# Two-layer graph network, layer 0: half of the scatters moved from the edge stage to the node stage

## Chip, cores, metric

One core of one Trainium2 chip runs the whole program in one launch. The metric is the time of one launch in device microseconds (us); the time of a kernel is the median of several runs.

## What is computed

50000 nodes with 96 features, 25000 edges from `src` to `dst`, sorted by `dst` (its density falls toward high nodes: it is 50000 times the square of a uniform number). All is fp32. Two residual layers:

```python
h = relu(layernorm(x))
msg  = relu(h[src] + edge_attr_96 @ W_edge.T + b_edge)
aggr = segment_sum(msg, dst)                        # one row for each node
x = x + relu(((1 + eps) * h + aggr) @ W1.T + b1) @ W2.T + b2
h = relu(layernorm(x))
x = x + layer1(h, src, dst, edge_attr_4)            # unchanged by the edit
```

Layer 1 is of the same build with batch norms: a node product, an edge feature product of the four edge attributes (its first part, `ef`, is computed beside layer 0), a message product and another segment sum.

## The kernel before

The node table `x` stays in SBUF as 394 tiles of 128 nodes by 96 (`k.R`). Work is cut into groups of four tiles: 49 groups of 512 edges (`EG`), 98 groups of 512 nodes (`NG`). The edges are taken from the highest `dst` down. The program is a chain of stages, each a block of hand-written streams for the five engines with semaphores, at whose end all engines meet: `edge_phase_0`, `node_phase`, layer 1's edge stage, `final_phase`.

**edge_phase_0.** Each engine runs through steps; what a step does for a group lags by its depth in the pipeline. For a group, GpSimd gathers 512 rows of x by `src` from HBM with four indirect DMAs (L331). VectorE takes layernorm statistics of these and of eight node tiles (L408, L410), ScalarE forms h (L478). TensorE adds the edge product and, by a product with the identity, h (L514, L515), and ScalarE's relu makes the message (L471). VectorE compares the `dst` of 128 edges with those of the 256 of their pair of tiles (L419, `S`); TensorE's product S by message (L531, `tot`) then has in each row the sum over all edges of the pair of tiles with the same `dst`. So that a node is added once, VectorE counts equal `dst` at earlier rows (L447, four passes whose output is junk) and turns the scatter index of every later row of a node to a dump row (L451 to L455). GpSimd scatters `tot` with an accumulating indirect DMA for each tile (L345), two tiles together as a **pair**; since read and write of two pairs on one row must not cross, a pair waits until the pair before has landed. The table of sums, `agg0`, is zeroed by 32 DMAs ahead of the first scatter. Beside it run the edge features for layer 1 (L521, L485, L401), and mean and rstd of each node are kept (L398, L399).

**node_phase.** For each node group SP loads the sums (L595); GpSimd subtracts the mean from x and, after VectorE's scaling (L719), adds the sums (L628, L623); TensorE transposes (L752) and multiplies with W1 and W2 (L758, L745), ScalarE copies and applies relu between (L658, L663), VectorE adds to x (L691) and takes the statistics (L702, L727) of the next layernorm, which ScalarE and others apply (L651, L617, L714); h1 is stored (L591). SP also zeroes layer 1's sums here (L597). GpSimd issues no DMA in this stage.

**Layer 1** scatters 34 groups beside its gathers and leaves 24 pairs to run beside `final_phase`, whose blocks of nodes are taken from the highest down and are loaded once a table says that the pairs that reach them have landed (L790, L1266). It has no edit.

## Time and profile before

| | us |
|---|---|
| median of 3 runs | 2067.05 |
| lowest, highest | 2063.82, 2069.45 |
| the profiled execution, its own time | 2070.41 |
| its span, first to last instruction | 2068.4 |
| busy in the span: TensorE, VectorE, ScalarE, GpSimd | 1432.0, 1039.6, 675.9, 1443.4 |
| granted TensorE clock, mean | 0.718 |

The profile names engines PE (TensorE matmul), PEld (its weight loads), DVE (VectorE), ACT (ScalarE), POOL (GpSimd). Times start at the first instruction. An indirect DMA on POOL is busy while GpSimd writes its descriptors; the transfer goes on behind it. In brackets stands the idle time of the engine before an instruction and what ended it. Busy shares over the span mix four stages with different limits, so the stages are read one by one. TensorE's clock is a share of 2.4 GHz: 0.50 is 1.2 GHz.

### The profile page before, as it was taken

Reading aid. Unit: us, or ns where it says so; the run is one execution under the profiler, and the core shown is the slowest. Engines: PE = TensorE matmul, PEld = TensorE weight load, DVE = VectorE, ACT = ScalarE, POOL = GpSimd, SP = SyncE. Lnnn points to the kernel's source line nnn. Section 1 sums busy time; section 2 is a strip of 40 time slices with the busy share of each in tenths; the row PEclk is TensorE's granted clock in tenths of the full one; section 3 lists DMA queues with packets and bytes.
Section 4 is the critical chain, followed back from the end, with each engine's and each line's share of the span. In section 5 each row is a group of like instructions: output and inputs, shape, how many; then the busy total and the mean of one; then the engine's idle time right before and its main releaser. Section 6 shows DMA issues by size and latency. Waiting matters only on the chain. (4 is left out here: it accounts for less than half of the span.)

```text
span 2068.4 us, 30143 instructions
## 1 busy us (share of the span) xinstructions
PE 1432.0 (69%) x7082; PEld 1112.0 (54%) x7082; DVE 1039.6 (50%) x4071; ACT 675.9 (33%) x1524; POOL 1443.4 (70%) x1291
## 2 busy tenths in 40 slices
PE   1876667766666268888848888888665556867981
PEld 0655555555555245555536777777543344547981
DVE  3455545555554169999933444444465552212430
ACT  1222222222222048888834444444200001112430
POOL 4488888888887577777563777777877787763333
PEclk9975555555555579999957888888766666766995
DMA  8754554555454255555444666666566653327982
GB/s 310 261 110 101 107 109 107 111 110 109 99 110 87 26 158 193 199 191 199 167 144 126 152 152 155 153 155 153 124 159 144 150 128 73 84 46 194 312 259 37
DMA packets 211617, 298.29 MB, mean 144 GB/s; under 512 B 82980, under 2 KB 146084, under 8 KB 211528
## 3 DMA queue, kind: packets, MB, share of 16 engines
q1 hardware_dynamic: 129208, 229.62, 35.0%
q0 software_dynamic: 75264, 48.33, 17.7%
q10 hardware_dynamic: 7056, 19.27, 2.5%
q8 instruction: 41, 0.67, 0.1%
q14 instruction: 48, 0.39, 0.1%
HBM read 171.26 MB, written 125.84 MB: 144 GB/s over the span
## 5 line engine op out<-in xcount | busy, mean ns | idle before, releaser
L345 POOL DMA_INDIRECT agg<-e_tot,e_scatter_idx x196 | 315.7, 1611 | 111.3 <-issue 59.2
L790 POOL DMA_INDIRECT agg<-layer_tot,all_scatter_row x144 | 232.9, 1617 | 83.9 <-issue 42.4
L331 POOL DMA_INDIRECT e_xs<-in_x,e_gather_idx x196 | 219.0, 1117 | 76.4 <-issue 40.6
L514 PE MATMUL e_ps_pre<-layer_w_e,e_eaT 97*128 97x96 f32 x392 | 129.2, 433 | 203.8 <-ACT e_h L478 178.7
L937 POOL DMA_INDIRECT e_h_src<-h,all_src_row x196 | 191.5, 977 | 65.3 <-issue 60.5
L937 POOL DMA_INDIRECT e_h_dst<-h,all_dst_row x196 | 188.3, 961 | 59.7 <-issue 56.1
L514 PEld LDWEIGHTS e_ps_pre<-layer_w_e,e_eaT 97*128 97x128 f32 x392 | 104.9, 328 | 217.8 <-ACT e_h L478 164.2
L531 PEld LDWEIGHTS e_ps_tot<-e_msg,e_same_dst 128*128 128x128 f32 x784 | 171.0, 330 | 75.7 <-issue 68.5
L531 PE MATMUL e_ps_tot<-e_msg,e_same_dst 128*128 128x96 f32 x784 | 182.5, 427 | 3.8 <-DVE e_same_dst L419 3.8
L1167 PE MATMUL e_ps_u<-all_w_node,layer_hold 97*128 97x96 f32 x784 | 134.0, 326 | 71.7 <-DVE layer_hold L993 71.0
L1155 PE MATMUL e_ps_tot<-e_msg,e_same_dst 128*128 128x97 f32 x784 | 167.0, 393 | 22.5 <-issue 22.5
L993 DVE SCALAR_TENSOR_TENSOR layer_hold<-e_ps_u,layer_hold 128x384 f32<-128x384 f32 (+1 forms) x99 | 54.6, 552 | 252.8 <-ACT layer_hold L1091 252.8
L1167 PEld LDWEIGHTS e_ps_u<-all_w_node,layer_hold 97*128 97x128 f32 x784 | 121.8, 234 | 99.6 <-issue 98.5
L1155 PEld LDWEIGHTS e_ps_tot<-e_msg,e_same_dst 128*128 128x128 f32 x784 | 158.1, 304 | 29.0 <-issue 28.8
L745 PEld LDWEIGHTS n_ps_w<-layer_w,n_r1T 97*128 97x128 f32 x784 | 95.4, 191 | 132.8 <-ACT n_r1T L663 116.1
L790 POOL DMA_INDIRECT agg<-layer_hold,all_scatter_row x52 | 80.9, 1556 | 108.0 <-DMA agg<-layer_hold,all_scatter_row 87.9
L428 DVE COPY e_scatter_idx<-all_scatter_row 128x4 int32 (+1 forms) x49 | 8.3, 170 | 290.3 <-DMA agg<-e_tot,e_scatter_idx 290.3
L745 PE MATMUL n_ps_w<-layer_w,n_r1T 97*128 97x96 f32 x784 | 110.2, 284 | 51.8 <-ACT n_r1T L663 51.8
L623 POOL TENSOR_TENSOR n_agg<-n_h,n_agg 128x384 f32<-128x384 f32 x98 | 98.2, 1002 | 59.5 <-DVE n_h L719 58.4
L488 ACT ACTIVATE e_std<-e_var,all_ln_eps 128x12 f32<-128x12 f32 x49 | 14.9, 303 | 378.4 <-DVE e_var L439 378.3
L515 PE MATMUL e_ps_pre<-e_h,all_ident 128*128 128x96 f32 x392 | 124.3, 421 | 0.0
L1306 DVE TENSOR_TENSOR all_x<-f_ps_o,all_x 128x384 f32<-128x384 f32 x98 | 54.7, 558 | 135.3 <-PE f_ps_o L1350 135.3
(162 smaller groups left out, 3250.3 us busy)
## 6 DMA issues: line engine op xcount, KB each, us to landing
e_dst_row<-in_dst_row SPq DMA_DIRECT2D x98, 256.0 KB, 3.3
agg<-n_zero SPq DMA_DIRECT2D x49, 388.0 KB, 3.0
f_agg<-agg SPq DMA_DIRECT2D x49, 388.0 KB, 4.9
agg<-e_zero SPq DMA_DIRECT2D x32, 591.0 KB, 9.1
all_x<-in_x SPq DMA_DIRECT2D x49, 384.0 KB, 3.6
n_agg<-agg SPq DMA_DIRECT2D x98, 192.0 KB, 2.5
h<-n_h SPq DMA_DIRECT2D x98, 192.0 KB, 1.9
layer_hold<-h SPq DMA_DIRECT2D x98, 192.0 KB, 3.0
```

Source lines behind the costliest of these rows:

```text
L331: pool.indirect_dma_start(out=xs[:, s, j, :], out_offset=None, in_=xrows, in_offset=bass.IndirectOffsetOnAxis(ap=gidx[:, s, j:j + 1], axis ...
L345: pool.indirect_dma_start(out=aggrows, out_offset=bass.IndirectOffsetOnAxis(ap=sidx[:, t.slot(6), j:j + 1], axis=0), in_=tot[:, t.slot(6), ...
L514: T.matmul(ps_pre[s][:, j, :], eaT[:, s, j * P:(j + 1) * P], k.w_e0[:, :], start=True, stop=False)
L515: last = T.matmul(ps_pre[s][:, j, :], k.ident[:, :], h[:, s, j, :], start=False, stop=True)
L531: last = T.matmul(ps_tot[s][:, j, :], S[:, s, i, (j % 2) * P:(j % 2 + 1) * P], msg[:, s, i, :], start=(u == 0), stop=(u == 1))
L623: pool.tensor_tensor(agg[:, s, :, :], h0[:, t.slot(2), :, :], agg[:, s, :, :], ALU.add).then_inc(hh_made, 1)
L745: last = T.matmul(ps_2[s][:, j, :], r1T[:, s, j * P:(j + 1) * P], k.w2[:, :], start=True, stop=True)
L790: pool.indirect_dma_start(out=aggrows, out_offset=bass.IndirectOffsetOnAxis(ap=k.scatter_row[:, g * G + j:g * G + j + 1], axis=0), in_=tot ...
L937: pool.indirect_dma_start(out=to[:, s, j, :], out_offset=None, in_=hrows, in_offset=bass.IndirectOffsetOnAxis(ap=row[:, g * G + j:g * G + ...
L1155: last = T.matmul(ps_tot[:, j, :], S[:, s, i, (j % 2) * P:(j % 2 + 1) * P], msg[:, s, i, :], start=(u == 0), stop=(u == 1))
L1167: last = T.matmul(ps_u[:, j, :], h1T[:, u % 2, j * P:(j + 1) * P], k.w_node[:, :], start=True, stop=True)
L1306: V.tensor_tensor(k.R[:, tiles(of), :], ps_o[g % 2][:, :, :], k.R[:, tiles(of), :], ALU.add).then_inc(y_made, 1)
```

## The change

The groups of edges get classes. 26 groups (the odd ones from 3 to 47, and 12, 24, 36) are `LIVE0`: scattered beside the gathers, four steps behind. Groups 0, 1, 2 are `KEPT0`: their `tot` stays in SBUF and is scattered after the live ones. 19 others are `SPILLED0`: `tot` is stored to HBM (`tots`). The last 40 pairs (group 48 and the spilled) are issued by GpSimd in `node_phase`, which loads `tots` back in four slots; each is counted in `pairs_done`.

The edge stage also computes h0 = relu(layernorm(x)) of all nodes on ScalarE, eight tiles a step, and stores it to HBM; `node_phase` loads it. It builds a table `need0` of the pair that each block of nodes has to wait for. Layer 1's sums are zeroed here, one DMA a step from step 8 on. h is added by VectorE rather than by TensorE. The message has a 97th column, a weight that falls by 1.7 with the row's rank; a row of `tot` whose 97th column exceeds 2.55 times its own weight is a later row of its node, which replaces the four passes. Node means, index copies and one or two steps of lag are gone, and all loops are written out. `node_phase` takes blocks of two groups (49) from the highest down; sums and h0 are joined by VectorE (ScalarE first copies h0 to PSUM), which also copies the transposed tiles; ScalarE applies the whole next layernorm and issues the h1 store.

The diff, cut to its core:

```diff
+TAIL_LAG = 4
+LIVE0 = tuple(sorted(set(range(3, EG - 1, 2)) | {12, 24, 36}))
+KEPT0 = (0, 1, 2)
+SPILLED0 = tuple(g for g in range(EG - 1) if g not in LIVE0 and g not in KEPT0)
+ORDER0 = LIVE0 + KEPT0 + (EG - 1,) + SPILLED0
+FIRST_TAIL0 = 2 * (len(LIVE0) + len(KEPT0))
+PAIRS = 2 * EG
+NB = NG // 2
+BLOCK = 2 * W
+TOTS = 4
...
+def scatter_pair0(pool, k, scattered, table, order, tot_of, at):
+    g, pair = order[at // 2], at % 2
+    if at:
+        for u in range(2):
+            pool.wait_ge(scattered[u], 16 * at)
+        settle_waits(pool, k.pool_mark)
+    for u in range(2):
+        j = 2 * pair + u
+        pool.indirect_dma_start(out=table, out_offset=bass.IndirectOffsetOnAxis(ap=k.scatter_row[:, g * G + j:g * G + j + 1], axis=0),
+                                in_=tot_of(g)[:, j, :], in_offset=None, compute_op=ALU.add).then_inc(scattered[u], 16)
...
+                for t in range(EG + 4):
+                    if 1 <= t <= 6:
+                        zeros("agg0", 4 + (t - 1) * (ZN - 4) // 6, 4 + t * (ZN - 4) // 6, agg0_zeroed)
+                    if 8 <= t < 8 + ZN1:
+                        zeros("agg1", t - 8, t - 7, agg1_zeroed)
+                    if t == 8:
+                        sp.dma_start(d["h1"][:, NT:TILES, :], zero[:, 0:(TILES - NT) * C].rearrange("p (t c) -> p t c", c=C)).then_inc(agg1_zeroed, 16)
...
+                    g = at(t, 3)
+                    if g is not None:
+                        sp.wait_ge(h0_made, g + 1)
+                        sp.dma_start(d["h0"][:, tiles(2 * g, 2 * G), :], h0[:, g % 2, :, :]).then_inc(h0_out[g % 2], 16)
...
+                for t in range(EG + TAIL_LAG):
                     for half in range(2):
-                        if t.live(6):
-                            for j in (2 * half, 2 * half + 1):
-                                scatter(t, j)
-                        if t.live(0):
+                        if at(t, TAIL_LAG) in LIVE0:
+                            scatter(t - TAIL_LAG, half)
+                        if t < EG:
                             for j in (2 * half, 2 * half + 1):
                                 gather(t, j)
-                steps(pool, step)
-                for u in range(2):
-                    pool.wait_ge(scattered[u], pairs_landed(EG))
+                for g in KEPT0:
+                    for pair in range(2):
+                        scatter(g, pair)
...
+                        V.tensor_tensor(h[:, s, :, :], ps_pre[s][:, :, :], h[:, s, :, :], ALU.add).then_inc(sum_made, 1)
...
-                            last = V.scalar_tensor_tensor(junk[:, j, 0:n], dr[:, s, at:at + n], k.dst_f[:, span(g * G + j, 1)],
-                                                          first[:, j % 2, 0:n], ALU.is_equal, ALU.mult, accum_out=earlier[:, s, j:j + 1])
...
+                        V.tensor_tensor(dup[:, s, :], ps_tot[s][:, :, C], first_limit[:, :], ALU.is_gt).then_inc(dup_made, 1)
...
+                        A.copy(tot0_of(k, g), ps_tot[g % 2][:, :, 0:C]).then_inc(tot_out, 1)
+                    g = at(t, 1)
+                        act.wait_ge(ef_made, g + 1)
+                    n = at(t, 2)
+                        nodes(n, range(G))
+                        act.wait_ge(var_made, g + 1)
+                    g = at(t, 2)
+                        act.wait_ge(sum_made, g + 1)
+                            act.wait_ge(tot_made, g - 1)
+                        A.activation(msg[:, g % 2, :, 0:C], h[:, g % 2, :, :], ACT.Relu).then_inc(msg_made, 1)
+                        nodes(g, range(G, 2 * G)).then_inc(h0_made, 1)
...
-                            T.matmul(ps_pre[s][:, j, :], eaT[:, s, j * P:(j + 1) * P], k.w_e0[:, :], start=True, stop=False)
-                            last = T.matmul(ps_pre[s][:, j, :], k.ident[:, :], h[:, s, j, :], start=False, stop=True)
+                            last = T.matmul(ps_pre[s][:, j, :], eaT[:, s, j * P:(j + 1) * P], k.w_e0[:, :], start=True, stop=True)
...
+                for q in range(NB):
+                    b = NB - 1 - q
+                    if q >= D:
+                        sp.wait_ge(h_made, 2 * (q - D) + 2)
+                    sp.dma_start(h0[:, q % D, :, :], d["h0"][:, tiles(2 * b, 2 * G), :]).then_inc(h0_in[q % D], 16)
+                    if q >= D:
+                        sp.wait_ge(T_made, 2 * (q - D) + 2)
+                    turns = sp.value_load(k.need0[0:1, b:b + 1], min_val=1, max_val=PAIRS + 1)
+                    sp.wait_ge(pairs_done, turns)
+                    sp.dma_start(agg[:, q % D, :, :], d["agg0"][:, tiles(2 * b, 2 * G), :]).then_inc(agg_in[q % D], 16)
...
-                        pool.tensor_tensor(agg[:, s, :, :], h0[:, t.slot(2), :, :], agg[:, s, :, :], ALU.add).then_inc(hh_made, 1)
...
+                for i in range(TOTS):
+                    tots_load(i)
+                for where in range(FIRST_TAIL0, PAIRS):
+                    g = ORDER0[where // 2]
+                    if g in SPILLED0 and where % 2 == 0:
+                        i = SPILLED0.index(g)
+                        pool.wait_ge(tots_in[i % TOTS], landed(i // TOTS))
+                    scatter_pair0(pool, k, k.scattered0, aggrows, ORDER0, tot_of, where)
+                    pool.sem_inc(pairs_done, 1 + where if where == FIRST_TAIL0 else 1)
+                    if g in SPILLED0 and where % 2 == 0:
+                        i = SPILLED0.index(g) + TOTS - 1
+                        if TOTS <= i < len(SPILLED0):
+                            tots_load(i)
+                for u in range(2):
+                    pool.wait_ge(k.scattered0[u], 16 * PAIRS)
+                pool.sem_inc(pairs_done, 1)
...
+                        A.copy(ps_h[n % 2][:, :, :], h0[:, q % D, n % 2 * G:(n % 2 + 1) * G, :]).then_inc(h_made, 1)
...
+                        V.scalar_tensor_tensor(part, ps_h[n % 2][:, :, :], k.one_eps[:, :], part, ALU.mult, ALU.add).then_inc(hh_made, 1)
...
+                        V.tensor_copy(hhT[:, n % 2, :], ps_T[n % 2][:, :]).then_inc(hhT_made, 1)
```

GpSimd in the steady part of `edge_phase_0`, by the issue orders; two steps of before, then one live step and one with gathers alone of the change (`agg` rows are scatters, `e_xs` rows gathers):

```order
L345 DMA agg<-e_tot,e_scatter_idx 50432x96
L331 DMA e_xs<-in_x,e_gather_idx 128x96 x2
L337 REGISTER_ALU
L343 ISA [waits e0_sidx_made,e0_tot_out]
L345 DMA agg<-e_tot,e_scatter_idx 50432x96 [waits e0_scattered0,e0_scattered1]
L345 DMA agg<-e_tot,e_scatter_idx 50432x96
L328 REGISTER_ALU
L329 REGISTER_ALU [waits e0_gidx_made]
L331 DMA e_xs<-in_x,e_gather_idx 128x96 [waits e0_h_made]
L331 DMA e_xs<-in_x,e_gather_idx 128x96
L343 ISA
L345 DMA agg<-e_tot,e_scatter_idx 50432x96 [waits e0_scattered0,e0_scattered1]
```

```order
L391 DMA e_xs<-in_x,all_src_row 128x96 x2
L391 DMA e_xs<-in_x,all_src_row 128x96 [waits e0_h_made]
L391 DMA e_xs<-in_x,all_src_row 128x96 x3
L224 DMA agg<-layer_tot,all_scatter_row 50432x96 [waits layer0_scattered01,layer0_scattered00,e0_tot_out,e0_srow_made]
L224 DMA agg<-layer_tot,all_scatter_row 50432x96
L391 DMA e_xs<-in_x,all_src_row 128x96 [waits e0_h_made]
L391 DMA e_xs<-in_x,all_src_row 128x96
L224 DMA agg<-layer_tot,all_scatter_row 50432x96 [waits layer0_scattered00,layer0_scattered01]
L224 DMA agg<-layer_tot,all_scatter_row 50432x96
```

Of two steps' eight scatters four are left; the gathers are the same.

GpSimd from the end of `edge_phase_0` (L248 before, L306 in the change) into `node_phase` (from the wait at the barrier on):

```order
L345 DMA agg<-e_tot,e_scatter_idx 50432x96 [waits e0_scattered1,e0_scattered0,e0_tot_out,e0_sidx_made]
L345 DMA agg<-e_tot,e_scatter_idx 50432x96
L345 DMA agg<-e_tot,e_scatter_idx 50432x96 [waits e0_scattered0,e0_scattered1]
L345 DMA agg<-e_tot,e_scatter_idx 50432x96
L248 UNCONDITIONAL_BRANCH [waits e0_scattered1,e0_scattered0]
L604 UNCONDITIONAL_BRANCH [waits barrier_Pool_Activation_PE_DVE_SP_gather]
L609 MEMSET n_zero 128x776
L628 TENSOR_TENSOR n_h<-all_x,layer_mean 128x384 [waits n0_hh_made] x2
L623 TENSOR_TENSOR n_agg<-n_h,n_agg 128x384 [waits n0_agg_in0,n0_h0_made]
```

```order
L224 DMA agg<-layer_kept,all_scatter_row 50432x96 [waits layer0_scattered01,layer0_scattered00,e0_tot_out,e0_srow_made]
L224 DMA agg<-layer_kept,all_scatter_row 50432x96
L224 DMA agg<-layer_kept,all_scatter_row 50432x96 [waits layer0_scattered00,layer0_scattered01]
L224 DMA agg<-layer_kept,all_scatter_row 50432x96
L306 UNCONDITIONAL_BRANCH
L705 UNCONDITIONAL_BRANCH [waits barrier_Pool_Activation_PE_DVE_SP_gather]
L712 DMA n_tots<-tots 128x384 x4
L224 DMA agg<-layer_tot,all_scatter_row 50432x96 [waits layer0_scattered00,layer0_scattered01]
L224 DMA agg<-layer_tot,all_scatter_row 50432x96
L224 DMA agg<-layer_tot,all_scatter_row 50432x96 [waits layer0_scattered00,layer0_scattered01]
L224 DMA agg<-layer_tot,all_scatter_row 50432x96
L224 DMA agg<-n_tots,all_scatter_row 50432x96 [waits layer0_scattered01,n0_tots_in0,layer0_scattered00]
```

The kept groups are scattered ahead of the barrier, the others behind it, where the additions to the sums were.

ScalarE, one steady step of `edge_phase_0`:

```order
L471 ACTIVATE e_msg<-e_ps_pre 128x384 [waits e0_tot_made,e0_pre_made]
L478 ACTIVATE e_h<-e_xs,e_nbias,e_rstd 128x96 [waits e0_pre_made,e0_nb_made]
L478 ACTIVATE e_h<-e_xs,e_nbias,e_rstd 128x96 x3
L485 ACTIVATE e_efT<-e_ps_ef,all_b_ef 96x512 [waits e0_ef_out0,e0_efst_made,e0_ef_made]
L488 ACTIVATE e_std<-e_var,all_ln_eps 128x12 [waits e0_rs_made,e0_var_made]
L495 COPY e_tot<-e_ps_tot 128x384 [waits e0_scattered1,e0_scattered0,e0_tot_made]
L471 ACTIVATE e_msg<-e_ps_pre 128x384 [waits e0_tot_made,e0_pre_made]
```

```order
L556 ACTIVATE e_h<-e_xs,e_nbias,e_rstd 128x96 [waits e0_msg_made,e0_nb_made]
L556 ACTIVATE e_h<-e_xs,e_nbias,e_rstd 128x96 x3
L562 COPY layer_tot<-e_ps_tot 128x384 [waits e0_spilled0,e0_tot_made]
L570 ACTIVATE e_efT<-e_ps_ef,all_b_ef 96x512 [waits e0_ef_out0,e0_efst_made,e0_ef_made]
L543 ACTIVATE e_h<-all_x,e_nbias,e_rstd 128x96 [waits e0_h0_out1]
L543 ACTIVATE e_h<-all_x,e_nbias,e_rstd 128x96 x3
L578 ACTIVATE e_std<-e_var,all_ln_eps 128x12 [waits e0_var_made]
L584 ACTIVATE e_msg<-e_h 128x4x96 [waits e0_tot_made,e0_sum_made]
L543 ACTIVATE e_h<-all_x,e_nbias,e_rstd 128x96 x4
```

The message now comes behind the edge features, four activations of h0 and the root; the other four of h0 stand behind it. TensorE's sums, one step later, wait for `e0_msg_made`, and in its queue the edge projection and the edge feature product (L632) follow them.

## Rows read from the trace of the kernel before

**Rows 1.** The windows view: busy us (instructions) of each engine in four stretches, TensorE's clock, DMA.

```profile
200.00:640.00 440.00, 304.43 (x1107) 239.74 (x1107) 229.57 (x1271) 103.71 (x261) 360.48 (x262) 0.50 0.50 108
760.00:1020.00 260.00, 209.61 (x1210) 135.98 (x1209) 254.18 (x1121) 209.61 (x518) 184.54 (x261) 1.00 0.59 195
1875.00:2000.00 125.00, 124.58 (x1068) 124.17 (x1067) 49.14 (x89) 52.16 (x89) 43.53 (x28) 0.93 0.95 292
40.00:60.00 20.00, 12.07 (x40) 8.54 (x40) 11.35 (x67) 4.71 (x12) 3.80 (x4) 1.00 1.03 397
```

**Rows 2.** GpSimd's timeline, one steady step of the edge stage: start, length, idle before.

```profile
300.31 1.63 POOL L345 DMA_INDIRECT agg<-e_tot,e_scatter_idx  x1 [0.30 <-issue]
...
304.12 1.02 POOL L331 DMA_INDIRECT e_xs<-in_x,e_gather_idx  x1 [0.30 <-issue]
...
313.66 1.65 POOL L345 DMA_INDIRECT agg<-e_tot,e_scatter_idx  x1 [0.31 <-issue]
```

**Rows 3.** GpSimd's timeline: pairs at the edge stage's end, and in the last stage.

```profile
719.10 1.56 POOL L345 DMA_INDIRECT agg<-e_tot,e_scatter_idx  x1 [2.68 <-issue]
...
724.93 1.56 POOL L345 DMA_INDIRECT agg<-e_tot,e_scatter_idx  x1 [2.41 <-DMA agg<-e_tot,e_scatter_idx]
...
1902.94 1.56 POOL L790 DMA_INDIRECT agg<-layer_hold,all_scatter_row  x1 [4.76 <-DMA agg<-layer_tot,all_scatter_row]
...
1992.39 1.55 POOL L790 DMA_INDIRECT agg<-layer_hold,all_scatter_row  x1 [7.05 <-issue]
```

**Rows 4.** The timeline, all engines: the first instructions of layer 0's node stage and layer 1.

```profile
732.21 0.91 DVE L670 MEMSET n_r1T<- 1x1024 f32 x1 [25.59 <-PEq L248]
...
1042.40 0.13 POOL L925 IOTA e_turn_i<- 98x1 int32 x1 [3.88 <-POOLq L577]
```

**Rows 5.** GpSimd's timeline, its first scatter.

```profile
76.92 1.63 POOL L345 DMA_INDIRECT agg<-e_tot,e_scatter_idx  x1 [23.96 <-DMA agg<-e_zero]
```

**Rows 6.** TensorE's timeline, one steady step of the edge stage.

```profile
311.31 0.74 PE L514 MATMUL e_ps_pre<-layer_w_e,e_eaT 97*128 97x96 f32 x2 [4.80 <-ACT e_h L478]
...
314.96 2.02 PE L521 MATMUL e_ps_ef<-e_ea4T,all_w_ef 4*96 4x512 f32 x2
316.91 3.73 PE L531 MATMUL e_ps_tot<-e_msg,e_same_dst 128*128 128x96 f32 x16
```

**Rows 7.** ScalarE's timeline, the same step.

```profile
311.16 0.67 ACT L485 ACTIVATE e_efT<-e_ps_ef,all_b_ef 96x512 f32<-96x512 f32 x1
319.93 0.30 ACT L488 ACTIVATE e_std<-e_var,all_ln_eps 128x12 f32<-128x12 f32 x1 [8.10 <-DVE e_var L439]
...
320.50 0.49 ACT L471 ACTIVATE e_msg<-e_ps_pre 128x384 f32<-128x384 f32 x1
322.61 1.54 ACT L478 ACTIVATE e_h<-e_xs,e_nbias,e_rstd 128x96 f32<-128x96 f32 x4 [1.62 <-DVE e_nbias L397]
```

**Rows 8.** VectorE's timeline in the node stage; then one line's group, 1100 to 1700 us.

```profile
1002.07 0.52 DVE L691 TENSOR_TENSOR all_x<-n_ps_w,all_x 128x384 f32 x1
...
1002.74 0.74 DVE L702 BATCH_NORM_STATS2 n_bn<-all_x 128x6 f32 x4
1003.40 0.65 DVE L709 SCALAR_TENSOR_TENSOR n_nbias<-n_mean_var,n_rstd 128x4 f32<-128x4 f32 x1
...
1004.32 0.55 DVE L719 SCALAR_TENSOR_TENSOR n_h<-n_h,layer_rstd 128x384 f32<-128x384 f32 x1
...
1005.08 0.52 DVE L691 TENSOR_TENSOR all_x<-n_ps_w,all_x 128x384 f32 x1
...
L1055 DVE COPY e_h_dstT<-e_ps_dT 96x512 f32<-96x512 f32 x35 | 23.8, 679 | 70.9 <-PE e_ps_dT L1148 70.9
```

**Rows 9.** The timeline: a gather beside VectorE's comparison.

```profile
325.26 1.78 POOL L331 DMA_INDIRECT e_xs<-in_x,e_gather_idx  x1 [0.30 <-DMA agg<-e_tot,e_scatter_idx]
...
325.32 1.12 DVE L419 TENSOR_SCALAR e_same_dst<-e_dst_row,all_dst_f 128x256 f32<-128x256 int32 x4
```

More of the change, by code:

```diff
@@ L183, in per_tile, with runs, tot0_of @@
     return a.rearrange("p (t o) -> p t o", o=1).broadcast_to([P, a.shape[1], C])
+TAIL_LAG = 4
[8 more added lines that the diff above has]
+TOTS = 4
+FIRST_RATIO = 1.7
+FIRST_LIMIT = 2.55
+assert sorted(ORDER0) == list(range(EG))
+def runs(order):
+    out, i = [], 0
+    while i < len(order):
+        n, step = 1, max(1, order[i + 1] - order[i]) if i + 1 < len(order) else 1
+        while i + n < len(order) and order[i + n] - order[i + n - 1] == step:
+            n += 1
+        out.append((order[i], step, n))
+        i += n
+    return out
+def scatter_pair0(pool, k, scattered, table, order, tot_of, at):
[8 more added lines that the diff above has]
+                                in_=tot_of(g)[:, j, :], in_offset=None, compute_op=ALU.add).then_inc(scattered[u], 16)
+def tot0_of(k, g):
+    if g in KEPT0:
+        return k.kept0[:, KEPT0.index(g), :, :]
+    return k.tot0[:, g % 2, :, :]
 def edge_phase_0(nc, d, k):
@@ L463, in _ @@
                 act.wait_ge(const_in, 16 * 10)
[L464 to L476 removed]
+                act.wait_ge(rank_made, 1)
@@ new lines, in nodes @@
+                def nodes(g, js):
+                    for j in js:
+                        last = A.activation(h0[:, g % 2, j, :], k.R[:, g * 2 * G + j, :], ACT.Relu,
+                                            bias=nb[:, g % 2, G + j:G + j + 1], scale=rs[:, g % 2, G + j:G + j + 1])
+                    return last
+                for t in range(STEPS):
+                    g = at(t, 2)
+                    if g is not None:
+                        s = g % 2
+                        act.wait_ge(nb_made, g + 1)
+                        if g >= 2:
+                            act.wait_ge(msg_made, g - 1)
@@ L489, in step @@
-                    if t.live(5):
-                        g, s = t.group(5), t.slot(5)
-                        act.wait_ge(tot_made, done(g))
-                        if t.again(5):
-                            for u in range(2):
-                                act.wait_ge(scattered[u], pairs_landed(g - 1))
-                        A.copy(tot[:, s, :, :], ps_tot[s][:, :, :]).then_inc(tot_out, 1)
-                steps(act, step)
+                    g = at(t, 3)
+                    if g is not None:
+                        act.wait_ge(tot_made, g + 1)
+                        slot_free(g)
+                        A.copy(tot0_of(k, g), ps_tot[g % 2][:, :, 0:C]).then_inc(tot_out, 1)
@@ new lines, in apply @@
+                def apply(n):
+                    if live(n) is not None:
+                        q, g = n // 2, x_group(n)
+                        if n % 2 == 0:
+                            act.wait_ge(nb_made, q + 1)
+                            if q >= 3:
+                                act.wait_ge(h1_out[q % 3], landed(q // 3 - 1))
+                        for j in range(G):
+                            i = n % 2 * G + j
+                            last = A.activation(h1[:, q % 3, i, :], k.R[:, g * G + j, :], ACT.Relu, bias=nb[:, q % 2, i:i + 1], scale=rs[:, q % 2, i:i + 1])
+                        last.then_inc(h1_made, 1)
```

702 lines of the change are left out of this document (366 added, 336 removed).

## Prediction

> **What bounds the kernel now.** I read the windows first [rows 1]: in layer 0's edge stage (200 to 640 us) GpSimd shows 360 of 440 us busy with indirect DMAs alone, TensorE 304, VectorE 230, ScalarE 104, the DMA engines half. The 0.3 us between two of GpSimd's DMAs is issue time, so its queue is full. GpSimd's timeline of one steady step [rows 2] gives the price: from 300.31 to the same scatter of the next step, 313.66, pass 13.35 us, four scatters of about 1.6 us, four gathers of 1.0 and more, 0.3 after each. The stage is descriptor-bound, and half of the descriptors are gathers, half scatters.
>
> A pair of scatters waits for the landing of the pair before. GpSimd's timeline prices that [rows 3]: 5.83 us from pair to pair at the end of this stage, with nothing beside (719.10 to 724.93), and (1992.39 − 1902.94) / 10 = 8.9 in the last stage, which has such a tail already, beside matmuls and transfers at 292 GB/s and a DMA share of 0.95 [rows 1, 3]. The ends of the stages [rows 4]: when the node stage begins, VectorE has been idle for 25.59 us, for the last pairs. It begins at 732.2 and ends at 1042.4: 310.2 us in which GpSimd scatters nothing, and VectorE is busy 254 of 260 us [rows 1]. So two stages with different limits stand one behind the other, and the change moves scatters from one to the other. Whatever follows 1042.4 has no edit; I carry it over unchanged.
>
> **Start.** The first scatter waits for the zeroing of the sums, 76.92 [rows 5]. It now needs three gathered groups more than that, and h0 stores lie ahead of it too: about 2.7 MB more at the 397 GB/s of this stretch [rows 1], 7 us, and 3 us for the tables that the new stage builds. First scatter at 87; bounds 77 (all hidden) and 97 (twice that).
>
> **Edge stage, GpSimd.** 26 groups are scattered beside the gathers instead of all. A live step costs it 13.35 us as now [rows 2], a step of gathers alone 4 × 1.0 + 4 × 0.3 = 5.2, up to 8 if each met VectorE's comparison (below). Over the 45 steps from group 3 to group 47, 26 live and 19 not: (26 × 13.35 + 19 × 5.2) / 45 = 9.9 us a step.
>
> **Edge stage, the compute loop.** That is low enough for another chain to decide. The orders show it: TensorE's sums wait for this step's message, and behind them in its queue stand the projection of the edges and the edge feature product; ScalarE then has to copy the edge features, do the second half of h0, the square root and the next message. Priced by rows at the clock that this stage is granted, 0.50 [rows 1]: sums 3.73; projection 1.8, half of the 3.65 from 311.31 to 314.96, since the identity products in between are gone; edge features 1.95 to the next start [rows 6]; copy 0.67, root 0.30, message 0.49, four activations of h0 1.54 as for the four of h [rows 7]; 0.2 for handovers: **10.7 us**. Removed work (identity products, junk passes, index copies, node statistics) is at nothing beyond this: VectorE had slack, 230 of 440. The eight activations of h0 cost ScalarE 3.1 us a step, half of them in the loop. No row shows a loop of this shape: below lies GpSimd's 9.9, above the step of before, 13.35. I take 10.7, as its terms are rows.
>
> DMA: a step moves 108 GB/s × 13.35 us = 1.44 MB now; it gains 0.38 (h0) and 0.59 (zeroing of layer 1's sums), and loses about 0.15 of scatters: 2.25 MB in 10.7 us, 210 GB/s. The engines' share was 0.50 × 13.35 = 6.7 us and gains 1 MB at 397 GB/s, 2.5 us, less some 0.7 for the scatters: about 0.8 of the step. The cover is thin: see rival C.
>
> End of this stage: 87 + 44 × 10.7 = 558; three times (groups 11 to 13, 23 to 25, 35 to 37) three live groups stand in a row, 3 × 13.35 on GpSimd against 3 × 10.7, 8 us each, of which gathers issued ahead take most: 9 us in all (bounds 0 and 24). Then eight pairs with nothing beside them (group 47's two and the six of the kept groups), 7 starts 5.83 apart and 7.3 from the last start to the next stage (724.93 to 732.21) [rows 3, 4], 48: **615** in place of 732, minus 117. The kept pairs stay ahead of the barrier, so of 46 deferred pairs 40 lie in the node stage.
>
> **Node stage.** What VectorE does per block of two groups, by its rows [rows 8], each less the 0.08 us by which the next starts before the recorded end (1002.74 + 0.74 against 1003.40): statistics 2 × 0.66, sum with h0 2 × 0.47 as for the same form now, addition to x 2 × 0.44, the copy of the transposed sums, now its own, 2 × 0.60 (0.68 in the later stage that has it), and variance, reciprocal and bias in seven small operations, about 1.3: 5.6, with waits **6.0 us**; today two groups take 6.0 too (1002.07 to 1005.08 is one). Bounds 5.6 and 6.6. ScalarE and TensorE, each 210 of 260 us busy now [rows 1], stay below: the one only trades this copy for one of h0, the other keeps its products. 12 us to the first, 49 × 6.0 = 294, 15 of drain, 4 of barrier: **325** against 310, plus 15. The zeroing is gone from here, but it was not on the path.
>
> GpSimd's 40 pairs run beside it: 233 us at 5.83, 356 at 8.9 [rows 3]. Blocks load and store 1.15 MB per 6 us, 190 GB/s, as today's groups do with their zeroing (195), and the pairs come on top, some 240: between the two, 7 I take. The last block needs the last pair, at 8 + 39 × 7 + 3 = 284, while VectorE comes to that block at 300. Hidden, by little.
>
> **Sum:** −117 + 15 = −102. From the profiled execution's 2070.4 that is **1968**. The median of the runs is 3.4 below this execution, which lies just above their spread (2063.82 to 2069.45); I leave the number as it is. Its own range, from the start (±10), the node stage (±15) and 0.4 us either way in the loop (±18), taken as independent: 1943 to 1993.
>
> **Rivals.**
> (A) **TensorE gets the full clock in the edge stage.** It works 9.3 us of each 13.35 at a stretch (311.31 to 316.91 + 3.73), after a pause of 4.80, and still is granted 0.50 [rows 1, 6]; this speaks for half clock, but the pause shrinks to 3.2 us. At double clock, its 7.5 us become 3.7, and GpSimd's 9.9 binds: 87 + 44 × 9.9 + 9 + 48 = 580, so 1933; with a clock that goes up and down, between. The Trainium skill (TensorE: Matmul & The Clock Gate, What's actually happening) says that the default is throttled and that activity releases the throttle; by that rule this case would have it at full clock already, and the rows contradict it. 18%.
> (B) **The tail becomes the bound of the node stage.** At 8.9 us a pair [rows 3]: 8 + 39 × 8.9 + 3 = 358, plus the last block and the drain 21 and the barrier 4 = 383, 58 more than forecast: 2026. For it: this stage's DMA share is already 0.59 without scatters [rows 1]. Against: the share next to the 8.9 was 0.95. It starts to cost above 7.4 us a pair; in the middle, 2000. 14%.
> (C) **Transfers stretch the edge step.** Three live groups in a row need six pairs in three steps; at 8.9 a pair they take 53 us where 32 pass, three times over; and gathers queue behind them on GpSimd. With a share over 0.8 the step goes to about 12: 44 × 1.3 = 57 more, 2025. 12%.
> (D) **Slower than before: VectorE holds back GpSimd's descriptors in the node stage.** A gather takes 1.02 us, and 1.78 when VectorE's comparison over 128x256 runs beside it [rows 2, 9]; VectorE is busy there for nearly all the time. If each scatter were held so, twice 1.6 us more, a pair at 8.9 becomes 12.1, and the stage 8 + 39 × 12.1 + 28 = 508, plus 198 instead of 15: 2151. It decides from 10.0 us a pair, (310 + 117 − 36) / 39, where the node stage outgrows what the edge stage saved. Against: in the last stage scatters take 1.56 beside VectorE's additions, as they do alone [rows 3]. The Trainium skill (SBUF — State Buffer, SBUF: two separate sides) says that descriptors of a GpSimd DMA wait while VectorE holds the port that both share. It is so by the gather row; whether VectorE's operations of the node stage hold it is what no row shows. 4%.
> (E) **The change does more than its barrier lets it in my reading:** the kept pairs beside the node stage, 35 us less, 1933. The order has them ahead of the barrier. 2%.
>
> **How the numbers follow.** Forecast 50%, A 18, B 14, C 12, D 4, E 2. The range leaves out D, the lower half of A and the ends of B and C: 1912 to 2045. Within 0.3% of 2067 (what a measurement can tell from none) lies nothing but the way from B to D, 2%; D is slower, 4%; the rest, 94%, is faster.
>
> **What would show it.** The first scatter near 87; from 200 to 500 us the first scatters of two live groups that are two steps apart 21.4 us from each other, TensorE's clock there 0.50, and GpSimd idle for a good part of the gather steps (A: 19.8 us, clock above 0.50, GpSimd never idle; C: 24, its idle time ended by landings). The node stage begins at 615 and takes 325; VectorE over 90% busy; the last pair lands over 15 us before VectorE's last addition (B: the aggregate load of the last blocks waits for pairs, 8 to 9 us apart; D: scatters over 2 us each). Layer 1 takes 1026 us as before. Wrong in kind would be a node stage with TensorE at 0.50 for most of it, or a layer 1 that changes by over 10 us, of which I count nothing.

## The result, and the profile after

| | before | changed |
|---|---|---|
| median of 4 runs, us | 2067.45 | 1952.59 |
| lowest to highest | 2063.82 to 2069.45 | 1948.06 to 1958.18 |
| profiled execution, span | 2070.4, 2068.4 | 1953.5, 1951.7 |

The ratio is 0.9448 (95% interval 0.9419 to 0.9476): 5.5% faster, 115 us. The forecast was 1968, with 1943 to 1993 for its own case.

The ends of the stages first, against [rows 4, 5]: GpSimd's first scatter, the first pair of group 47, the first instruction of the node stage and of layer 1.

```profile
85.42 1.65 POOL L224 DMA_INDIRECT agg<-layer_tot,all_scatter_row  x1 [25.89 <-issue]
...
556.32 1.56 POOL L224 DMA_INDIRECT agg<-layer_tot,all_scatter_row  x1 [9.90 <-issue]
...
604.55 0.91 DVE L785 MEMSET n_r1T<- 1x1024 f32 x1 [44.75 <-PEq L306]
...
925.84 0.12 POOL L1056 IOTA e_turn_i<- 98x1 int32 x1 [34.24 <-POOLq L688]
```

The node stage begins at 604.5 instead of 732.2 (615 was forecast), takes 321.3 us instead of 310.2 (325), and layer 1 takes 1951.7 − 925.8 = 1025.9, as before (1026.0).

The windows in the middle of the two stages (busy us and instructions of TensorE, its weight loads, VectorE, ScalarE and GpSimd, then TensorE's granted clock, the DMA share and GB/s), against [rows 1]:

```profile
200.00:500.00 300.00, 197.94 (x715) 151.90 (x716) 155.66 (x784) 168.31 (x442) 212.64 (x177) 0.51 0.74 214
640.00:870.00 230.00, 192.91 (x1141) 138.04 (x1139) 223.01 (x858) 211.38 (x531) 107.05 (x78) 1.00 0.86 235
```

TensorE, VectorE and ScalarE now work about alike in the edge stage, none over two thirds of the time, GpSimd 213 of 300 us, and the transfers take three quarters. With 0.3 us of issue before each of its 177 DMAs GpSimd comes to 266 of 300 us, so it is idle only for a ninth of the time, and not for a good part of the gather steps as forecast. In the node stage VectorE is busy 223 of 230 us.

One common step of the edge stage, TensorE's timeline and then ScalarE's. A step runs from one message to the next, and each engine waits in turn for the one before: this is the loop of the forecast. L613 are the sums, L624 the projection, L632 the edge features; L570 copies these, L543 is h0, L578 the root, L584 the message:

```profile
125.65 3.70 PE L613 MATMUL e_ps_tot<-e_msg,e_same_dst 128*128 128x97 f32 x16 [2.86 <-issue]
129.15 1.91 PE L624 MATMUL e_ps_pre<-layer_w_e,e_eaT 97*128 97x96 f32 x8
130.99 2.02 PE L632 MATMUL e_ps_ef<-e_ea4T,all_w_ef 4*96 4x512 f32 x2
135.87 1.35 PE L613 MATMUL e_ps_tot<-e_msg,e_same_dst 128*128 128x97 f32 x5 [2.86 <-issue]
...
133.04 0.68 ACT L570 ACTIVATE e_efT<-e_ps_ef,all_b_ef 96x512 f32<-96x512 f32 x1 [3.17 <-PE e_ps_ef L632]
133.63 1.53 ACT L543 ACTIVATE e_h<-all_x,e_nbias,e_rstd 128x96 f32<-128x96 f32 x4
135.06 0.29 ACT L578 ACTIVATE e_std<-e_var,all_ln_eps 128x12 f32<-128x12 f32 x1
135.25 0.51 ACT L584 ACTIVATE e_msg<-e_h 128x384 f32<-128x384 f32 x1
```

From start to start: 3.50 and 1.84 on TensorE, 2.05 from its edge features to ScalarE's copy of them, 0.59, 1.43, 0.19 on ScalarE, 0.62 to the next sums: 10.22 us. 30 of the 48 distances from message to message are within 0.03 us of 10.21. GpSimd's timeline over two such steps, the first scatter of a live group's first pair, of its second pair and of the next live group's first pair:

```profile
126.72 1.62 POOL L224 DMA_INDIRECT agg<-layer_tot,all_scatter_row  x1 [0.34 <-issue]
...
134.43 1.62 POOL L224 DMA_INDIRECT agg<-layer_tot,all_scatter_row  x1 [1.60 <-DMA agg<-layer_tot,all_scatter_row]
...
146.31 1.63 POOL L224 DMA_INDIRECT agg<-layer_tot,all_scatter_row  x1 [0.75 <-issue]
```

19.6 us from live group to live group. From 200 to 500 us the twelve distances of this kind run from 17.9 to 21.9 us, median 19.8: GpSimd makes up between the rows of three what it lost in them, so its distances are no measure of the loop. 21.4 was the forecast's sign and 19.8 that of rival A, but the granted clock stayed at 0.51. The second pair comes 7.7 us after the first, 1.60 us of it waiting for the first pair to land, which the two gathers between them no longer hide. In the kernel before, two gathers lay between pairs too, 6.4 or about 7.2 us apart (300.31 to 306.73, and 320.12 to 327.35 with a gather of 1.78 us in between), without such a wait.

A row of three live groups (11 to 13) looks otherwise. There GpSimd waits ahead of a second pair, ScalarE ahead of the copy of the sums and VectorE ahead of its statistics:

```profile
191.65 1.62 POOL L224 DMA_INDIRECT agg<-layer_tot,all_scatter_row  x1 [2.71 <-issue]
...
196.83 0.48 ACT L562 COPY layer_tot<-e_ps_tot 128x384 f32<-128x384 f32 x1 [7.13 <-DMA agg<-layer_tot,all_scatter_row]
...
199.76 0.74 DVE L493 BATCH_NORM_STATS2 e_bn<-e_xs 128x6 f32<-128x96 f32 x4 [10.19 <-DMA e_xs<-in_x,all_src_row]
```

ScalarE's copy of the sums stands 7.13 us until the scatter of the group two before has landed and freed its slot, and VectorE stands 10.19 us for gathered rows. The steps here last 15.5 and 13.3 us. With all three rows of this kind, the 470.9 us from first scatter to group 47's (85.42 to 556.32) are 44 × 10.21 = 449 and 22 more.

The end of the node stage: the first tail pair, the last one, the load of the last block's sums on SP's queue, and VectorE's first instruction on it.

```profile
607.37 1.66 POOL L224 DMA_INDIRECT agg<-layer_tot,all_scatter_row  x1 [0.30 <-issue]
...
888.19 1.55 POOL L224 DMA_INDIRECT agg<-n_tots,all_scatter_row  x1 [2.35 <-DMA agg<-n_tots,all_scatter_row]
...
893.29 0.32 SPq L701 DMA_DIRECT2D n_agg<-agg  x1
896.46 0.62 DVE L808 SCALAR_TENSOR_TENSOR n_agg<-n_ps_h,all_one_eps,n_agg 128x384 f32<-128x384 f32 x1 [17.53 <-DMA n_agg<-agg]
```

(888.19 − 607.37) / 39 = 7.20 us a pair. VectorE has nothing to do for 17.53 us, since the last block needs the last pair.

### The profile page after: what moved, and what is told of

Same layout as the page of the kernel before. It is cut to its first block and busy times, and to the rows that moved or that the text cites. A ratio compares the mean times of both kernels' runs of the same rounds, so it can differ in the third digit from the quotient of the medians.

```text
span 1951.7 us, 24300 instructions
## 1 busy us (share of the span) xinstructions
PE 1326.8 (68%) x6694; PEld 1031.8 (53%) x6694; DVE 954.1 (49%) x3312; ACT 834.9 (43%) x1966; POOL 1212.0 (62%) x1016
## 3 DMA queue, kind: packets, MB, share of 16 engines
q0 software_dynamic: 76480, 52.07, 19.6%
## 5 line engine op out<-in xcount | busy, mean ns | idle before, releaser
L613 PEld LDWEIGHTS e_ps_tot<-e_msg,e_same_dst 128*128 128x128 f32 x784 | 170.9, 330 | 244.8 <-issue 244.8
L613 PE MATMUL e_ps_tot<-e_msg,e_same_dst 128*128 128x97 f32 x784 | 181.4, 423 | 170.2 <-issue 164.4
L921 POOL DMA_INDIRECT agg<-layer_tot,all_scatter_row x144 | 233.3, 1620 | 85.5 <-issue 42.7
L224 POOL DMA_INDIRECT agg<-layer_tot,all_scatter_row x108 | 173.5, 1606 | 130.7 <-issue 88.8
L391 POOL DMA_INDIRECT e_xs<-in_x,all_src_row x196 | 191.4, 976 | 80.8 <-issue 54.6
L224 POOL DMA_INDIRECT agg<-n_tots,all_scatter_row x76 | 118.8, 1563 | 142.8 <-DMA agg<-n_tots,all_scatter_row 120.5
L1286 PE MATMUL e_ps_tot<-e_msg,e_same_dst 128*128 128x97 f32 x784 | 165.3, 390 | 23.0 <-issue 23.0
L762 ACT ACTIVATE n_h<-all_x,n_nbias,n_rstd 128x96 f32<-128x96 f32 x392 | 149.7, 456 | 0.5 <-ACT n_h L762 0.5
L543 ACT ACTIVATE e_h<-all_x,e_nbias,e_rstd 128x96 f32<-128x96 f32 x392 | 149.7, 454 | 0.0
L1216 ACT COPY layer_hold<-e_ps_hT 96x512 f32<-96x512 f32 x98 | 57.0, 582 | 192.0 <-PE e_ps_hT L1306 190.2
L1186 DVE COPY e_h_dstT<-e_ps_dT 96x512 f32<-96x512 f32 x49 | 33.4, 682 | 176.6 <-PE e_ps_dT L1279 176.6
L493 DVE BATCH_NORM_STATS2 e_bn<-e_xs 128x6 f32<-128x96 f32 x196 | 36.0, 246 | 157.5 <-DMA e_xs<-in_x,all_src_row 157.5
L1454 ACT COPY f_aggT<-f_ps_T 97x512 f32<-97x512 f32 x98 | 57.5, 587 | 127.8 <-PE f_ps_T L1473 127.8
```

The costliest lines, as they stand in the source:

```text
L224: pool.indirect_dma_start(out=table, out_offset=bass.IndirectOffsetOnAxis(ap=k.scatter_row[:, g * G + j:g * G + j + 1], axis=0), in_=tot_o ...
L391: pool.indirect_dma_start(out=xs[:, g % 4, j, :], out_offset=None, in_=xrows, in_offset=bass.IndirectOffsetOnAxis(ap=k.src_row[:, g * G + ...
L543: last = A.activation(h0[:, g % 2, j, :], k.R[:, g * 2 * G + j, :], ACT.Relu, bias=nb[:, g % 2, G + j:G + j + 1], scale=rs[:, g % 2, G + j ...
L613: last = T.matmul(ps_tot[s][:, j, :], S[:, s, i, (j % 2) * P:(j % 2 + 1) * P], msg[:, s, i, :], start=(u == 0), stop=(u == 1))
L762: last = A.activation(h1[:, q % 3, i, :], k.R[:, g * G + j, :], ACT.Relu, bias=nb[:, q % 2, i:i + 1], scale=rs[:, q % 2, i:i + 1])
L921: pool.indirect_dma_start(out=aggrows, out_offset=bass.IndirectOffsetOnAxis(ap=k.scatter_row[:, g * G + j:g * G + j + 1], axis=0), in_=tot ...
```

## Experiments

Each result is a ratio to the kernel before on the same chip, since its own median was 2072 to 2074 us there; the changed kernel has 0.9448. Places of stages come from one profile each.

**The rewrite without the move.** Only groups 38, 41, 44, 47 and 48 stay in the tail: 41 groups are live and 10 pairs are left to the node stage (the expectation miscounts them as 40 and 12).

```diff
-LIVE0 = tuple(sorted(set(range(3, EG - 1, 2)) | {12, 24, 36}))
+LIVE0 = tuple(g for g in range(3, EG - 1) if g not in (38, 41, 44, 47))
```

> The new stages, but nearly nothing moved: 40 groups are scattered beside the gathers, 12 pairs are left to the node stage. Theory 1 (GpSimd's descriptors bind a live step, and ScalarE's copy of the sums waits for the scatter of the group two before): a live step takes 13.4 to 14.3 us, the node stage begins at 690 to 715 and, with its tail far ahead of the blocks, takes 304 us instead of 321, so 2015 to 2040 in all. Theory 2 (the node stage is bound by its own compute, the 17.5 us of idle VectorE in it are no loss): it takes 321, 2032 to 2057 in all.

Ratio 1.0032 (1.0014 to 1.0049), profiled span 2070.1. The first scatter of the second pair in two neighbouring live groups, and the first instructions of the node stage and of layer 1:

```profile
382.47 1.62 POOL L224 DMA_INDIRECT agg<-layer_tot,all_scatter_row  x1 [2.88 <-issue]
...
397.69 1.62 POOL L224 DMA_INDIRECT agg<-layer_tot,all_scatter_row  x1 [2.70 <-issue]
...
750.86 0.91 DVE L785 MEMSET n_r1T<- 1x1024 f32 x1 [36.27 <-PEq L306]
...
1050.23 0.12 POOL L1056 IOTA e_turn_i<- 98x1 int32 x1 [228.32 <-POOLq L688]
```

The node stage takes 299.4 us, for theory 1 (304) and against theory 2 (321): without a long tail its compute is some 300, so in the change some 20 us are the tail's. But the edge stage ends at 751, later than the 690 to 715 expected, and the total misses both ranges: a live step costs 15.2 us (382.47 to 397.69) and not 13.35, GpSimd idle for 2.7 to 2.9 of it before its second pair, and ScalarE waiting for slots besides. With nearly all groups live the new structure gains nothing; the gain comes with the moved scatters.

**A third slot for the sums.**

```diff
-            k.tot0 = ph.sb("tot0", [P, 2, G, C])
+            k.tot0 = ph.sb("tot0", [P, 3, G, C])
```

(and the waits that go by `g - 2` go by `g - 3`.)

> Three slots for the sums instead of two. Theory 1 (where three live groups stand in a row, ScalarE's copy waits 6 to 7 us for the scatter that frees its slot, and the whole loop with it): the six long steps of 13 to 15.5 us shrink to 10.2 to 11.5, the node stage begins 10 to 20 us earlier, 1933 to 1943 in all. Theory 2 (the long steps are GpSimd's descriptor work, 3 x 13.35 against 3 x 10.2): within 3 us of 1953.

Ratio 0.9450 (0.9423 to 0.9477), node stage from 608.4: no gain, my theory falls. ScalarE's wait for a slot is gone, but the steps are as long (14.5, 15.3), and VectorE's statistics wait for gathers as in the change:

```profile
198.19 0.74 DVE L493 BATCH_NORM_STATS2 e_bn<-e_xs 128x6 f32<-128x96 f32 x4 [9.41 <-DMA e_xs<-in_x,all_src_row]
...
213.53 0.58 DVE L493 BATCH_NORM_STATS2 e_bn<-e_xs 128x6 f32<-128x96 f32 x3 [9.75 <-DMA e_xs<-in_x,all_src_row]
```

GpSimd delivers them late: with six pairs in three steps it takes 15.4 us from a scatter to the same one of the next group (190.51 to 205.89). The slot was the wait that showed, not the one that bound.

**TensorE's order.** Projection and edge features ahead of the sums in each step.

```diff
                 for t in range(STEPS):
-                    g = at(t, 3)
...
-                        last.then_inc(tot_made, 1)
                     g = at(t, 2)
...
                     g = at(t, 1)
...
+                    g = at(t, 3)
...
+                        last.then_inc(tot_made, 1)
```

> TensorE takes the projection and the edge features ahead of the sums, so both leave the loop message - sums - projection - edge features - copy - h0 - root - message. Theory 1 (this loop sets the step of 10.2 us): it falls to about 7.5, GpSimd's 9.8 binds, the node stage begins 12 to 20 us earlier, 1933 to 1941 in all, and the steps between the rows of three live groups alternate instead of all being 10.2. Theory 2 (transfers or GpSimd bind already): within 3 us of 1953.

Ratio 0.9447 (0.9412 to 0.9482), node stage from 602.0: no difference in time, yet the steps changed. They alternate now, 7.0 and 13.2 us and the like, 20.2 for two, where they were 10.21 each. The loop of 10.2 us was real and is gone; another bound lay right behind it. Waits by engine and line, 200 to 500 us (us in all, times, longest):

```profile
ACT layer_tot L562 <- DMA agg<-layer_tot,all_scatter_row: 101.4, 17, 7.7
...
POOL agg L224 <- issue: 28.8, 49, 3.1
POOL agg L224 <- DMA agg<-layer_tot,all_scatter_row: 22.0, 9, 3.5
```

GpSimd's scatters wait 22 us of 300 for a landing by the profile, up to 3.5 us at a time; the 28.8 under "issue" also hold the plain 0.3 us between two DMAs. The change has about the same, 17.5 and 32.6. The two slots hold ScalarE for 101 us (57.0 in the change). That wait is a consequence and not the bound: it is 104.3 us in the last of the kernels below that spread the pairs, which has three slots and is faster.

**The kept pairs behind the barrier.**

```diff
-FIRST_TAIL0 = 2 * (len(LIVE0) + len(KEPT0))
+FIRST_TAIL0 = 2 * len(LIVE0)
...
-                for g in KEPT0:
-                    for pair in range(2):
-                        scatter(g, pair)
```

> The six pairs of the kept groups are issued behind the barrier, in the node stage, so the tail has 46 pairs. Theory 1 (the tail of 7.2 us a pair is what ends the node stage): the edge stage ends 35 us earlier, the node stage takes 43 us longer (364), 1958 to 1966 in all. Theory 2 (the blocks' compute ends it, the tail is hidden): the node stage takes 321 to 325 and all of it 1918 to 1925.

Ratio 0.9465 (0.9432 to 0.9498), not to be told from the change's 0.9448 (0.9419 to 0.9476); profiled span 1961.3, 9.6 more. The node stage's first instruction, the wait for the last block, layer 1's first:

```profile
570.32 0.91 DVE L782 MEMSET n_r1T<- 1x1024 f32 x1 [9.30 <-PEq L306]
...
904.14 0.62 DVE L805 SCALAR_TENSOR_TENSOR n_agg<-n_ps_h,all_one_eps,n_agg 128x384 f32<-128x384 f32 x1 [29.74 <-DMA n_agg<-agg]
...
933.51 0.13 POOL L1053 IOTA e_turn_i<- 98x1 int32 x1 [34.38 <-POOLq L685]
```

The edge stage ends 34 us earlier, the node stage takes 363.2, 42 longer: what the edge stage saved is given back whole, and VectorE waits 29.7 us at its end. Had the tail been hidden, 1918 to 1925 were due. The tail ends this stage.

**Pairs spread over the gathers.** Four gathers lie between two pairs instead of two and six, a backlog of over two pairs is issued at once, and there are three slots. This runs in two orders of TensorE: `paced` has that of the change, `paced_pe` that of the run `pe_order`.

```diff
-                for t in range(EG + TAIL_LAG):
+                ready, since = [], 2
+                for t in range(EG + TAIL_LAG + 1):
+                    if at(t, TAIL_LAG) in LIVE0:
+                        ready += [(t - TAIL_LAG, 0), (t - TAIL_LAG, 1)]
                     for half in range(2):
-                        if at(t, TAIL_LAG) in LIVE0:
-                            scatter(t - TAIL_LAG, half)
+                        since += 1
+                        if ready and (since >= 2 or len(ready) > 2):
+                            scatter(*ready.pop(0))
+                            since = 0
```

> Three slots for the sums, and GpSimd issues at most one pair in each full step's worth of gathers (four gathers lie between two pairs, not two and six; a backlog over two pairs is issued at once). TensorE's order is as in the change. Theory 1 (two bounds lie at the same place: the loop through the message, 10.2 us a step, and GpSimd, which in a live step waits 1.7 to 2.9 us for the landing of the first pair before the second): the common steps stay at 10.2, only the steps of 14 to 15.5 us at the rows of three live groups shrink; the node stage begins 8 to 20 us earlier, 1935 to 1946 in all. Theory 2 (only GpSimd's wait binds): the common pair of steps falls from 20.4 to 18 us and all of it to about 1915.

Ratio 0.9302 (0.9287 to 0.9318), node stage from 577.0. All steps from the sixth on but the last are 10.21 us, those at the rows of three too, and VectorE waits for no gathered row from 200 to 500 us (121.8 us in the change). The loop binds alone now, and 28 us are won, more than the 8 to 20 that I gave it. The third slot alone had won nothing, so it is the spread, or both together.

> The same, and TensorE takes projection and edge features ahead of the sums. Theory 1 (both bounds are gone, GpSimd's descriptors are left, 13.35 for a live step and 5.0 for one of gathers): two steps take 17.9 to 18.6 us, the node stage begins 25 to 35 us earlier than in the change, 1918 to 1929 in all. Theory 2 (the transfers themselves bind two steps at 20 us, at a DMA share of 0.8): no more than the run without the other TensorE order gives.

Ratio 0.9267 (0.9251 to 0.9282), the lowest of all: 1.9% below the change. Two pairs on GpSimd, then the next stages:

```profile
305.84 1.62 POOL L224 DMA_INDIRECT agg<-layer_tot,all_scatter_row  x1 [1.25 <-issue]
...
314.77 1.62 POOL L224 DMA_INDIRECT agg<-layer_tot,all_scatter_row  x1 [0.30 <-issue]
...
566.45 0.91 DVE L790 MEMSET n_r1T<- 1x1024 f32 x1 [47.08 <-PEq L306]
...
886.98 0.12 POOL L1061 IOTA e_turn_i<- 98x1 int32 x1 [30.90 <-POOLq L693]
```

A pair every 8.93 us in the common case is two scatters and four gathers with hardly a wait: 17.9 for two steps (median from 200 to 500 us 18.1), and the edge stage ends at 566.4. What limited the change in its common steps was thus two things of the same height, the loop and the landing between the pairs: taking away the loop left them as long on average, hiding the landing left them at 10.21, and only both together made them shorter.

**Fewer bytes in the edge stage.** TensorE's order as above, GpSimd's as in the change; h0 is stored for one of eight tiles only, and the node stage reads x in its place, so layer 0's result is another.

```diff
-sp.dma_start(d["h0"][:, tiles(2 * g, 2 * G), :], h0[:, g % 2, :, :])
+sp.dma_start(d["h0"][:, tiles(2 * g, 1), :], h0[:, g % 2, 0:1, :])
...
-sp.dma_start(h0[:, q % D, :, :], d["h0"][:, tiles(2 * b, 2 * G), :])
+sp.dma_start(h0[:, q % D, :, :], d["x"][:, tiles(2 * b, 2 * G), :])
```

> TensorE's order as in the run before, GpSimd's as in the change, and the store of h0 cut to one of eight tiles (336 KB a step less); the node stage loads x in the place of h0, so the result of layer 0 is another. Theory 1 (other transfers delay the landing of the first pair, and GpSimd waits for it): from first pair to second pair of a live step pass 7.0 us or less instead of 8, and two steps take 19.0 to 19.6 instead of 20.2. Theory 2 (the landing is as long without the stores): no difference.

Ratio 0.9320 (0.9301 to 0.9338, two runs); first pair, second pair, next live group:

```profile
393.81 1.62 POOL L224 DMA_INDIRECT agg<-layer_tot,all_scatter_row  x1 [0.42 <-issue]
...
400.65 1.62 POOL L224 DMA_INDIRECT agg<-layer_tot,all_scatter_row  x1 [0.74 <-issue]
...
412.21 1.63 POOL L224 DMA_INDIRECT agg<-layer_tot,all_scatter_row  x1 [0.43 <-issue]
```

6.84 us between the pairs and 18.4 for two steps here. From 200 to 500 us the medians are 7.1 and 18.9, against 8.4 and 20.3 in pe_order: for theory 1, the pair at the edge of its 7.0. Other transfers do delay the landing, and GpSimd stood waiting for it. The node stage begins 25 us earlier than in pe_order. The changed kernel fits this by itself: the last zeroing DMA for layer 1's sums is issued at 431 us, and a pair's landing has a median of 4.7 us from 200 to 460 and of 3.9 from 480 to 540.

**Fewer bytes in the node stage.** h0 is loaded for three blocks and read again for all others, without ScalarE's wait for the load, so layer 0's result is another.

```diff
-                    sp.dma_start(h0[:, q % D, :, :], d["h0"][:, tiles(2 * b, 2 * G), :]).then_inc(h0_in[q % D], 16)
+                    if q < D:
+                        sp.dma_start(h0[:, q % D, :, :], d["h0"][:, tiles(2 * b, 2 * G), :]).then_inc(h0_in[q % D], 16)
```

> The node stage loads h0 for its first three blocks only and reads those again (so the result is another): 384 KB less for each block. Theory 1 (pairs of 7.2 us are the price of the stage's own transfers, and the tail ends the stage): a pair takes 6.2 to 6.7 us, the 17.5 us in which VectorE waits for the last pair vanish, the stage takes 300 to 306 us instead of 321, 1933 to 1940 in all. Theory 2 (a pair's time does not hang on them): 321 us, no difference.

Ratio 0.9320 (0.9304 to 0.9335). The window in the middle of the node stage:

```profile
640.00:860.00 220.00, 184.50 (x1093) 132.31 (x1092) 213.35 (x820) 202.17 (x508) 111.92 (x80) 1.00 0.72 169
```

A pair takes 6.66 us ((867.40 − 607.57) / 39), VectorE waits for no pair any more, the stage takes 298.8 us (604.76 to 903.57). The stage's own loads make the tail slow.

**The split again**, on the paced kernel with the new TensorE order, beside the change once more.

> The changed kernel once more, beside the three below on one chip: a ratio to the kernel before within 0.3% of 0.9448, so that theirs can be held against it.

> As paced_pe, with the 26 live groups spread evenly over groups 3 to 47, so that never three stand in a row. Theory 1 (what is left above 18 us for two steps are the rows of three, where six pairs fall due at once): no step over 14 us is left, the node stage begins 5 to 12 us earlier than in paced_pe (566), ratio 0.921 to 0.925. Theory 2 (GpSimd's descriptors are the bound all along, and a row of three only borrows from the steps behind it): within 3 us of paced_pe, ratio 0.9255 to 0.928.

```diff
+LIVE0 = tuple(g for g in range(3, EG - 1) if ((g - 2) * 26) // 45 != ((g - 3) * 26) // 45)
```

> One group more is live, so two pairs leave the tail of the node stage. Theory 1 (the edge stage pays 7.7 us of descriptors for it, the node stage gives back two pairs of 7.2, as VectorE waits 17 to 19 us for the last): 7 us or so less than spread26. Theory 2 (the last wait is not the tail's): 8 us more.

> Two groups more are live, four pairs fewer in the tail. Theory 1: the wait for the last pair is down to nothing after 17 to 19 us of 28.8, so the node stage gives back 17 to 19 and the edge stage costs 15.4: within 4 us of spread26, and slower than spread27. Theory 2: 15 us more than spread26.

| | ratio (95%) | node stage from, takes | VectorE's wait for the last pair |
|---|---|---|---|
| change again | 0.9452 (0.9429 to 0.9475) | 607.8, 324.5 | 23.0 |
| spread26 | 0.9295 (0.9268 to 0.9322) | 573.7, 320.6 | 17.1 |
| spread27 | 0.9304 (0.9287 to 0.9320) | 588.7, 311.4 | 11.9 |
| spread28 | 0.9294 (0.9276 to 0.9313) | 594.8, 303.3 | 2.4 |

Spreading the groups gains nothing: the last message comes at 513.7 in spread26 and at 514.0 in paced_pe, which fits GpSimd's work as the bound, from which a row of three only borrows. spread26's ratio is even above both ranges expected, with an interval that overlaps paced_pe's; its edge stage ends 7 us later, with one pair more left for the stretch with nothing beside (groups 44, 46 and 47 are live). For each group taken out of the tail the node stage gives back 9.2 and 8.1 us. For the first, two pairs of 7.2 were expected, and the edge stage pays 15.0 instead of 7.7, so spread27 is not 7 us faster; for both, 17.3 against 17 to 19 expected, and 21.1 paid instead of 15.4. The three are within each other's intervals: the split is flat here.

## Why the prediction held, point by point

The kind of the change and its total held, but not every step did. That the total came so close is in part luck: the loop (22 us too long) and the compute of the node stage (26 too long) were set off for the most part by the rows of three (13 too short) and by a tail that was not hidden (22).

- **Start**, 87: 85.4.
- **The loop sets the common step**: right in kind, and shown by pe_order, which broke it. The term was mis-sized: 10.7, measured 10.21. I added recorded lengths (3.73 for the sums), while each next instruction starts 0.1 to 0.2 us before the recorded end (3.50 to the projection). Over 44 steps that is 22 us.
- **"9 us in all" for the three rows of three**: 22 measured, close to the bound of 24. "Gathers issued ahead take most" was the failed step: next to nothing was ahead, as VectorE waited for gathered rows 27 times from 200 to 500 us, 121.8 us in all. A live step costs GpSimd more than the 13.35 that I carried over: 15.2 in all_live. Rival C had the mechanism (gathers queue behind pairs at slower landings, share 0.74 to 0.8) and too high a price: the common step did not lengthen. The two errors, 22 less and 13 more, leave 9 of the 10.5 us by which the stage ended earlier than forecast.
- **Eight pairs alone**, 48: 48.2 (556.32 to 604.55).
- **GpSimd's 9.9 us a step, well below the loop**: this failed for the change's order of issue. The 9.9 is the mean step that paced_pe reaches ((514.0 − 50.5) / 47 = 9.86), where landings are hidden. In the change's order the waits for landings, which I put at nothing, lift it: pe_order, without the loop, takes (552.3 − 50.2) / 47 = 10.7, and the change 10.8. So rival A's price (1933 at double clock) could hardly have come, as pe_order took the loop away and gained nothing. The rule of the Trainium skill (TensorE: Matmul & The Clock Gate, What's actually happening) that activity releases the throttle is not what the rows show here either: the edge feature product takes 1056 ns in the median of the changed kernel's edge stage and 587 at its shortest, so TensorE is at the low level in all but a few steps, though it works 7.4 of 10.2 us at a stretch.
- **Node stage 325**: 321.3, by an error on either side. Its compute is 299 us (all_live, no_h0_load), where I had 325: a block takes 5.64 us, which is the 5.6 of the rows, and the 0.4 that I added for waits (20 us over 49 blocks) was not there; start and drain are shorter as well. And the tail of 7.2 us a pair (7 forecast) is not "hidden, by little" but ends the stage, 17 to 23 us late. That is rival B, at a lower threshold than the 7.4 that I gave it, because the blocks are faster: (299 − 36) / 39 = 6.7, with the forecast's 36 us around the pairs. no_h0_load, at 6.66, lies just below it and waits for no pair.
- **D** did not come: scatters take 1.55 to 1.60 us in the node stage (38 pairs from `tots`), so VectorE's work doesn't hold their descriptors, busy at 97% as it is. The Trainium skill (SBUF — State Buffer, SBUF: two separate sides) is not contradicted, as no operation of this stage was shown to hold the port; a gather beside VectorE's comparison is the row that agrees [rows 9]. **E** did not come; kept_tail, which has its order, wins nothing by it.
- The sum: −127.7 for the edge stage and +11.1 for the node stage are −116.6, against −117 + 15 = −102.

## What to carry to other kernels

Add a chain by distances from start to start, not by recorded lengths, and carry over a queue's cost only together with the waits that the new traffic puts into it. When an edit that removes a bound changes the pattern of the steps but not their sum, look for a second bound of the same height before dropping the theory, and take both away together. Work moved beside another stage is paid there once it is the last to end: before moving more, compare its end with the end of the compute.
